# Latent attention with its 32 turns written out, its context prepared at the program's start, and its side work reordered

## The edit

- The context's normalisation, the mask tiles and the constants of the layer move from the layer's start into the program's first block (`LatentContext`), beside the load of `x`. The tiles that were cleared (`probT`, `total`, `v`, and others) are no longer cleared.
- All weights of the layer are loaded at its start, and GpSimd splits those of one pair at a time, two pairs ahead. The copies from tile to tile and the loads within the loop go.
- The loop becomes 32 turns written out. Semaphore targets are constants, and the work for turns that don't exist goes, as do the products for a ninth pair.
- The bound's fourth chunk goes ahead of the fourth chunk of scores, the context's stays behind it. `MT` goes ahead of `product(1)`, and `Y` behind it. `take_context` moves from VectorE to ScalarE. A bound waits only for `q_high`, not `q_low`.
- GpSimd adds 128x512 at a time, two additions where there was one of 128x1024.
- In the prologue KC and VC go ahead of the tokens' transposes, bounds alternate between two pairs of banks, and two of the tokens' four splits move behind the start of the turns.

```diff
-def constants(c):
+def constants(c, early):
...
+        @block.scalar
+        def _(act):
+            made.sync(act)
+            act.dma_start(c.vecs[:], d["vecs"]).then_inc(vecs_in, 16)
+            made.scalar(act, vecs_in)
+        @block.vector
+        def _(dve):
+            dve.wait_ge(ident_ready, 1)
+            made.vector(dve, vecs_in)
...
@@ latent_attention: SyncE
-                with sp.Fori(0, PAIRS // 2 - 1) as g:
...
+                sp.dma_start(w_all[:, 0:1], weights[:, 0:1, 0:2]).then_inc(first_in, 16)
+                sp.dma_start(wv[:], weights[:, :, 2]).then_inc(out_in, 16)
+                sp.dma_start(w_all[:, 1:], weights[:, 1:, 0:2]).then_inc(w_in, 16)
+                sp.dma_start(wo[:], c.dram["L1_wo"].rearrange("j p d -> p j d")).then_inc(out_in, 16)
@@ GpSimd
-                pool.memset(probT[:], 0.0).then_inc(filled, 1)
...
+                    for h in range(2):
+                        sums = total[:, turn % 2, h]
+                        if k == 1:
+                            pool.tensor_tensor(sums, probT[:, 0, h], probT[:, 1, h], ALU.add).then_inc(added[h], 1)
+                        else:
+                            pool.wait_ge(added[h], turn * TPB + k - 1)
+                            pool.tensor_tensor(sums[rows], sums[rows], probT[rows, k, h], ALU.add).then_inc(added[h], 1)
@@ TensorE, prologue
-                norm.wait(pe)
+                use_side(KC, 0)
+                pe.wait_ge(out_in, 32)
+                use_side(VC, 0)
+                norm.tensor(pe)
+                norm.wait_parts(pe, 0)
+                use_side(KL, 0)
@@ TensorE, turns
-                with pe.Fori(0, TURNS // LOOP) as g:
-                    for j in range(LOOP):
...
-                        scores(turn, j, b, u, w, 3)
-                        bound_next(3)
-                        bound_next(4)
-                        beside(V4, 1)
-                        product(turn, b, u, w, 0)
...
-                        scores(turn, j, b, u, w, 4)
-                        beside(Y, -1)
-                        product(turn, b, u, w, 1)
-                        beside(MT, 1)
+                for turn in range(TURNS):
...
+                    if more:
+                        bound(turn + 1, 3)
+                    scores(turn, 3)
+                    if more:
+                        bound(turn + 1, 4)
+                        use_side(V4, turn + 1)
+                    product(turn, 0)
+                    if p + 1 < PAIRS and b < BATCH - 1:
+                        use_side((KC, NKC, VC)[b], p + 1)
+                    scores(turn, 4)
+                    if more:
+                        use_side(MT, turn + 1)
+                    product(turn, 1)
+                    if turn > 0:
+                        use_side(Y, turn - 1)
@@ VectorE, turns: the order of one turn
+                        read_bound(turn + 1, 2)
+                        mix(turn - 1)
+                        scale_keys(turn + 2)
+                        read_bound(turn + 1, 3)
+                        read_bound(turn + 1, 4)
+                        high_queries(turn + 2)
+                        take_lead(turn + 1)
+                        low_queries(turn + 2)
+                        add_result(turn - 1)
```

More of the change, by code:

```diff
@@ L206, in vector, with part @@
             last.then_inc(self.staged[0], 1)
[L207 to L211, removed]
+        self.step = step
+        for b in range(parts if self.split else 0):
+            self.part(dve, b)
+    def part(self, dve, b):
+        self.wait(dve, b)
+        at = slice(b * SEQ, (b + 1) * SEQ)
+        self.step(dve.tensor_copy(self.high[:, at], self.c.normT[:, at]))
+        dve.tensor_tensor(self.low[:, at], self.c.normT[:, at], self.high[:, at], ALU.subtract).then_inc(self.parted, 1)
     def tensor(self, pe):
@@ L1111, in latent_attention @@
-    AHEAD_EXPS, AHEAD_ADDS, AHEAD_PV = 6, 4, 5
+    EARLY = [(KC, 0, 4), (VC, 0, 5), (KL, 0, 7), (Q, 0, 6), (NKC, 0, 2), (NKL, 0, 3), (NQL, 0, 4), (KL, 1, 5), (Q, 1, 7),
+             (V4, 0, 6), (NKL, 1, 2), (NQL, 1, 3), (MT, 0, 7)]
+    SIDES = [(kind, of) for kind, of, _ in EARLY]
+    for turn in range(TURNS + 1):
+        extra = {0: KC, 1: NKC, 2: VC}.get(turn % BATCH)
+        SIDES += [(kind, of) for kind, of, there in (
+            (KL, turn + 2, turn + 2 < TURNS), (NKL, turn + 2, turn + 2 < TURNS), (Q, turn + 2, turn + 2 < TURNS), (SUM, turn - 1, turn > 0),
+            (NQL, turn + 2, turn + 2 < TURNS), (V4, turn + 1, turn + 1 < TURNS),
+            (extra, turn // BATCH + 1, extra is not None and turn // BATCH + 1 < PAIRS and turn < TURNS),
+            (MT, turn + 1, turn + 1 < TURNS), (Y, turn - 1, turn > 0)) if there]
@@ new lines, in _ @@
+                pool.wait_ge(first_in, 16)
+                part_weights(0)
+                part_context(0)
+                part_keys(0)
+                pool.wait_ge(w_in, 16)
+                part_keys(1)
+                part_weights(1)
+                for turn in range(TURNS):
+                    add(turn, 1)
+                    if turn == 0:
+                        pool.tensor_tensor(c.resid[:], c.resid[:], bcast(c.row("L1_bout"), [TILES, None]), ALU.add).then_inc(bias_added, 1)
+                    if turn % BATCH == 1 and turn // BATCH + 2 < PAIRS:
+                        part_weights(turn // BATCH + 2)
+                    add(turn, 2)
+                    if turn + 2 < TURNS:
+                        part_keys(turn + 2)
+                    add(turn, 3)
+                    if turn % BATCH == 2 and turn // BATCH + 1 < PAIRS:
+                        part_context(turn // BATCH + 1)
+                    add(turn, 4)
@@ L1287, in halves, with use_side @@
                     return last
-                def use_side(kind, at, turn, p, b, u, w):
-                    out = side(at)
-                    if kind == KL:
-                        last = project(out, u, 1, norm.parts(b * SEQ, (b + 1) * SEQ))
+                def use_side(kind, of):
+                    out = side(kind, of)
+                    n = at(kind, of)
+                    if n >= len(EARLY):
+                        wait_read(pe, *SIDES[n - 1])
+                    p, b = of // BATCH, of % BATCH
+                    if kind == KL:
+                        if 2 <= of < BATCH:
+                            norm.wait_parts(pe, of)
+                        if b == 0 and p > 0:
+                            pe.wait_ge(w_parted, p + 1)
+                        last = project(out, p, 1, norm.parts(b * SEQ, (b + 1) * SEQ))
@@ L1301, in use_side @@
                         last = halves(out, lambda h: c.pairsum[:, HEAD[h]], lambda h: q_sq[:])
                     elif kind == V4:
-                        pe.wait_ge(out_in, 64 + p * 32)
                         for k in range(TPB):
                             for h in range(2):
-                                at = b * SEQ + k * P + h * D
-                                last = pe.matmul(out[HEAD[h], k * P:(k + 1) * P], c.normT[:, at:at + D], wv[:, u, :], start=True, stop=True)
+                                t = b * SEQ + k * P + h * D
@@ L1308, in use_side @@
+                                last = pe.matmul(out[HEAD[h], k * P:(k + 1) * P], c.normT[:, t:t + D], wv[:, p, :], start=True, stop=True)
                     elif kind == SUM:
-                        pe.wait_ge(added, turn * TPB + TPB + AHEAD_ADDS)
-                        last = halves(out, lambda h: all_one[:], lambda h: total[:, w, h, :])
+                        for h in range(2):
+                            pe.wait_ge(added[h], of * TPB + TPB)
+                        last = halves(out, lambda h: made.all_one[:], lambda h: total[:, of % 2, h, :])
@@ L1311, in use_side @@
                     elif kind == Y:
-                        pe.wait_ge(mixed_ready, turn + 2)
+                        pe.wait_ge(mixed_ready, of + 1)
                         for t in range(TPB):
                             for h in range(2):
-                                last = pe.matmul(out[HEAD[h], t * P:(t + 1) * P], mixedT[:, t * P + h * D:t * P + h * D + D], wo[:, u, :], start=True, stop=True)
+                                last = pe.matmul(out[HEAD[h], t * P:(t + 1) * P], mixedT[:, t * P + h * D:t * P + h * D + D], wo[:, p, :], start=True, stop=True)
@@ L1316, in use_side @@
                     elif kind == MT:
[L1317 to L1318 removed]
+                        pe.wait_ge(top_ready, of + 1)
+                        last = pe.transpose(out[:, 0:P], made.top_wide[:], c.ident[:])
                     elif kind == KC:
[L1320 removed]
+                        pe.wait_ge(w_parted, of + 1)
@@ L1328, in use_side, with bound @@
                     last.then_inc(side_done, 1)
-                def bound(turn, b, u, k, first=False):
+                def bound(turn, k, banks=4):
+                    p, b = turn // BATCH, turn % BATCH
                     if k == 0:
                         pe.wait_ge(k_ready, turn + 1)
```

(154 more changed lines are left out.)

657 lines of the change are left out of this document (245 added, 412 removed).

## What the kernel has to compute

```python
x = x + _L1_xattn_ref(ctx_1024, _layernorm(x), mask, ...)

xn = layernorm(ctx, ln_x_g, ln_x_b)            # context, 4 x 77 x 128
ln = layernorm(latents, ln_l_g, ln_l_b)        # tokens, 4 x 512 x 128
q = heads(ln @ Wq)
k, v = heads(concatenate([xn @ Wkv, ln @ Wkv], axis=1))
sim = einsum('bhid,bhjd->bhij', rmsnorm(q, qn_g) * scale, rmsnorm(k, kn_g))
sim = where(mask, sim, max_neg)
out = einsum('bhij,bhjd->bhid', softmax(sim), v)
return merge(out) @ Wout + bout
```

## The kernel as it stood

| | us |
|---|---|
| median of three runs (lowest, highest) | 2204.07 (2203.53, 2205.39) |
| the profiled execution, its own time | 2210.48 |
| its span in the trace | 2208.6 |
| TensorE busy over the span | 1911.2 (87%) |
| VectorE, ScalarE, GpSimd busy | 1267.7, 853.2, 678.6 |
| TensorE busy in 480 to 640 (inside the loop) | 147.93 of 160 |
| TensorE busy in 960 to 1120 (inside the loop) | 145.04 of 160 |
| second chunk's scores start in two turns that follow each other | 1139.92 and 1161.88 |
| in that turn: third chunk of the bound, `SUM`, `MT` start | 1145.23, 1145.82, 1158.21 |

### One profiled run, no edit

The page is one execution under the profiler, slowest core; times in us unless marked ns, Lnnn a source line. Parts: engine busy times, 40 slices in busy tenths (PEclk is TensorE's granted clock), DMA queues, the critical chain, the costliest instruction groups (busy, mean ns, idle before and its releaser), DMA issues. The chain is left out here.

```text
span 2208.6 us, 35547 instructions
## 1 busy us (share of the span) xinstructions
PE 1911.2 (87%) x12346; PEld 1335.2 (60%) x12346; DVE 1267.7 (57%) x2588; ACT 853.2 (39%) x1278; POOL 678.6 (31%) x458
## 2 busy tenths in 40 slices
PE   4978999479989989998996999959869999969798
PEld 2547999334444444444443788835546789947697
DVE  4755111556656565655665544459779975547533
ACT  2553434245545544554554222225510030045443
POOL 3321110335555564655563011033321222012110
PEclk9997999779999999999998899979979999979899
DMA  1000000100000000000000000000010000000000
GB/s 35 1 15 7 28 19 10 35 0 8 8 2 8 8 2 8 1 8 9 1 3 20 11 19 19 10 17 1 1 30 19 24 29 15 0 20 0 15 20 29
DMA packets 19844, 28.54 MB, mean 13 GB/s; under 512 B 3356, under 2 KB 13497, under 8 KB 19462
## 3 DMA queue, kind: packets, MB, share of 16 engines
q1 hardware_dynamic: 19718, 26.86, 3.9%
HBM read 23.71 MB, written 1.05 MB: 11 GB/s over the span
## 5 line engine op out<-in xcount | busy, mean ns | idle before, releaser
L1253 POOL TENSOR_TENSOR sb_L_total<-sb_L_total,sb_L_probT 128x1024 f32<-128x1024 f32 (+1 forms) x96 | 227.5, 2370 | 127.1 <-ACT sb_L_probT L1527 64.7
L1619 DVE TENSOR_REDUCE sb_L_top_tok<-banks 128x2 f32<-128x1024 f32 x132 | 161.8, 1226 | 81.2 <-PE banks L1339 81.1
L1525 ACT ACTIVATE sb_L_probT<-banks 128x1024 f32<-128x1024 f32 x128 | 130.0, 1015 | 120.1 <-PE banks L1370 112.3
L350 POOL TENSOR_TENSOR sb_L_prob<-sb_L_prob,sb_L_rsum 128x616 f32<-128x616 f32 (+1 forms) x96 | 98.1, 1045 | 227.0 <-DVE sb_L_rsum L566 227.0
L1380 PE MATMUL banks<-sb_L_probT,sb_L_v 128*64 128x512 f32 x520 | 138.2, 611 | 0.0
L1919 DVE SCALAR_TENSOR_TENSOR sb_L2f_hid<-banks,sb_L2f_weight,sb_L2f_hid 128x512 f32<-128x512 f32 x192 | 134.7, 744 | 3.2 <-PE banks L88 1.9
L1018 ACT ACTIVATE sb_L0f_hidden<-banks,sb_L0f_b 128x512 f32<-128x512 f32 x128 | 87.8, 689 | 112.8 <-PE banks L88 111.5
L1046 DVE SCALAR_TENSOR_TENSOR sb_resid<-banks,sb_L0f_weight,sb_resid 128x128 f32<-128x128 f32 x128 | 36.1, 344 | 164.5 <-PE banks L966 163.9
L1249 POOL TENSOR_TENSOR sb_L_total<-sb_L_probT 128x1024 f32<-128x1024 f32 x32 | 76.2, 2380 | 163.7 <-ACT sb_L_probT L1525 163.7
L966 PEld LDWEIGHTS banks<-sb_L0f_w,sb_L0f_hidden 128*128 128x128 f32 x1024 | 119.7, 192 | 2.8
L492 ACT ACTIVATE sb_L_probT<-banks 77x512 f32<-77x512 f32 x160 | 89.9, 590 | 80.7 <-PE banks L402 80.7
(11 more groups left out here) (460 smaller groups left out, 4589.6 us busy)
## 6 DMA issues: line engine op xcount, KB each, us to landing
sb_L2f_w<-L2f_w SPq DMA_DIRECT2D x12, 256.0 KB, 2.6
sb_L2f_w<-L2f_w SPq DMA_DIRECT2D x4, 768.0 KB, 4.3
sb_L1f_w<-L1f_gu SPq DMA_DIRECT2D x8, 336.0 KB, 3.0
sb_L0f_w<-L0f_w SPq DMA_DIRECT2D x8, 259.0 KB, 2.7
sb_L0f_w<-L0f_w SPq DMA_DIRECT2D x8, 256.0 KB, 2.9
sb_L1f_w<-L1f_dn SPq DMA_DIRECT2D x8, 168.0 KB, 2.9
sb_L3f_w<-L3f_w SPq DMA_DIRECT2D x9, 129.0 KB, 2.1
sb_L3f_w<-L3f_w SPq DMA_DIRECT2D x9, 128.0 KB, 2.2
```

The lines of the kernel that those rows point to most:

```text
L350: pool.tensor_tensor(grid, grid, bcast(rsum[:, i % PROBS, half], [None, KEYS]), ALU.mult).then_inc(normed, 1)
L1253: pool.tensor_tensor(sums[rows], sums[rows], probT[rows, k], ALU.add).then_inc(added, 1)
L1525: act.activation(probT[:, k], ps[:, slot:slot + 2, :], ACT.Exp).then_inc(exped, 1)
L1619: ins = dve.tensor_reduce(top_tok[:, :, k:k + 1].rearrange("p h k -> p (h k)"), ps[:, 4:6, :], AX.X, ALU.max)
```

## A guess before measuring

The prediction took TensorE to set the pace in the turns, busy 145 to 148 of 160 us. Jumps 13, turns 30, opening 26 and last turns 12, less 3 for the first block, gave 78 us: 2126 us, between 2100 and 2154.

## On the chip

New time over old: 0.9705, so faster.

The kernel after takes 2141.48 us (four runs, 2141.22 to 2143.38), the kernel before 2204.57 in the four runs beside it. The medians differ by 63 us. The ratio is 0.9705, with an interval from 0.9684 to 0.9726, which is a gain of 60 to 70 us. Predicted were 2126 us, from 2100 to 2154.

What follows compares the result with a forecast made beforehand.

Steps and rivals of the forecast that it cites:

- The turns: Latent layer's turns: bound's wait 0.5 us shorter, another 0.5 us from MT, earlier lead, constant targets; 31 turns, 30 us.
- second half microsecond: Each turn: 0.5 us for MT not waiting for Y's read, a lead ready earlier, and constant wait targets.
- Why only a part of the wait for the maxima went: Ahead of context's bound: VectorE's fourth-chunk read stays behind mix and keys' scaling, so only 0.5 us a turn goes.
- other branch: In the turns: if VectorE's maxima stop being TensorE's last wait, all 41 us go, near 2100 us.
- The jumps: Loop's three jumps back: TensorE's 13.1 us of waiting there goes, 13 us gained.
- The opening: Context's transposes to first scores: most of 20 us normalisation standstill goes, some 8 us by order; 26 us taken.
- The price in the first block: Program's first block: grows by the context's chain, costing some 3 us.
- The last turns: Last two turns: work for turns that don't exist goes, about 12 us of TensorE's time.
- The other side: 32 turns: fetching written-out code loses 4.4 us each, 140 us against 78 gained, 2266 us; given little, slower 0.03.

## Afterwards

### Why the prediction was near in its total and off in most of its parts

The change took 63 us off the median (2204.6 to 2141.5), where 78 were forecast. By the traces, the main causes are two. The latent layer's opening, from its first load to its first scores, went from 66.4 to 34.7 us (-32), for which the program's first block grew by 5. And its 32 turns with what follows them, up to the next layer, went from 712.5 to 667.4 us (-45): 19 from the three jumps back, 15 from the last turns, 14 from 29 ordinary turns, less 3 by which the first turns behind the opening became longer.

**The turns: 30 us forecast, 14 measured. This term missed.** The prediction gave 0.5 us a turn for the bound's fourth chunk one score earlier, and 0.5 for the transposed maxima ahead of the output product, an earlier lead and constant targets. The ordinary turn went from 21.31 to 20.84 us, by 0.47.
- The bound's order measured close to its 0.5: with that alone put back, the turn grew by 0.39 us, and TensorE's wait for the maxima went from 0.8 us a turn to 1.4.
- The transposed maxima's order measured 0.25: with that alone put back, the turn took 21.09 us, and TensorE waited 0.45 us in 16 turns for the read of the output product.
- Constant targets measured less than nothing: the kernel before with its loops written out, and nothing else, had turns of 21.45 us instead of 21.31. TensorE then waits 0.18 us in each turn for ScalarE's square of the keys, as it does in the kernel after, and never in the kernel before.
- The halved additions gave nothing that shows, as forecast: in a kernel with whole ones, which also had the weights' splits out of the turns, the turn took 20.79.
- 21.31 + 0.14 - 0.39 - 0.25 is 20.81, beside the 20.84 measured. The three add up, though the first was measured in the kernel before and the other two in the kernel after.

The step that failed is the second half microsecond, which had no wait behind it that the trace of before showed: a guess for three reorderings together, one of which cost time. The prediction also called 21.96 us "a turn". That is the longest of a pair's four, the one with the context's values; the mean is 21.31.

**Why only a part of the wait for the maxima went: right.** The prediction said that VectorE's read stays behind the chain of sums, logarithm, exponential, `mix` and key scaling. In the kernel after the read starts as the scaling ends, 0.4 us after its chunk lies ready. With the read put ahead of `mix` and the scaling, the wait fell from 0.76 to 0.40 us and the kernel took 2128.6 us. The prediction's other branch, that all 41 us could go, isn't open even then: the read takes 1.23 us, and the scores between bound and context bound about 1.

**The jumps: 13 us forecast, 19 measured.** The prediction took the loop's three jumps back at what TensorE waited there. The 13.1 us were TensorE's standstill, 4.83 us at most for one. But behind a standstill the clock granted to it is 0.50, 1.2 GHz, and matmuls that take 0.40 us take 0.63. A turn with a jump is 6.4 us longer on average, not 4.4. In the whole time the kernel with written-out loops alone gained only 5 to 7 us (ratio 0.9969, 0.9951 to 0.9988), as in its profiled execution the layers behind took 9 us more at a lower granted clock; that part isn't explained, and in the kernel after it is not there (the next two layers take 415.8 us, and 414.5 before). The Trainium skill, "Advanced Engine Details and Errata", section "Control Flow Timing", has a branch at about 51 ns and a compare with a branch at about 108 ns. The standstills in the trace, 4.83, 4.77 and 3.46 us, are far longer than that, so the branch alone doesn't make them. Three packets of instructions land in the first of them, all within its first 1.1 us; what fills the rest no run here has shown.

**The opening: 26 us forecast, 32 measured, by another mechanism.** The prediction saw TensorE stand for 20 us behind the context's normalisation and credited the move of that normalisation with most of them, with 8 for the order of the prologue. The runs show otherwise. With the context prepared at the layer's start and nothing else put back, the kernel took 2141.35 us, as the kernel after: the opening is 6.3 us longer, the first block 5.7 shorter. Without large clears and splits beside it, the chain delays the tokens' statistics by 9.2 us and not by 20.4. With the clears, the weights split at once and whole additions put back too, the statistics were late by 17.7 us, the opening took another 9.2 us, 50.2 in all, and the kernel 2148.8.

The clearing and the splitting run on GpSimd, and hold VectorE's `TENSOR_SCALAR` instructions up. One on 77x4 takes 3.59 us beside the clearing of `probT` and ends with it to 0.02 us, where it takes 0.17 alone. In the trace of before the same instruction takes 3.54 us, and the scaling of the context's rows 8.22 us beside two splits of 128x2048, where it takes 1.11: these two make up some 10 of the 11 us between 20.4 and 9.2. The Trainium skill, "SBUF — State Buffer", section "Who interferes with whom", says that VectorE and GpSimd share a pair of ports, that a `tensor_scalar` can run in a mode that uses it, and that then who issues first has it for its whole instruction. By that rule the small one waits for the clearing's end, and the trace agrees (414.59 and 414.57); that it ran in that mode no run here shows.

The last 16 us, between the 50.2 of that kernel and the 66.4 of before, go with what it still had of the change: keys and values of the context ahead of the transposes, bounds in two pairs of banks, two of the four splits of the tokens later, and no work for a turn that doesn't exist. Of these, 3 us lie ahead of the statistics, where before's splits were also larger and the scaling of the context's rows took 8.22 us and not 4.02. Another 5 lie between statistics and first key projection, and 9 between that and the first scores. In these last 9, TensorE's wait for the squares of the keys fell from 5.2 to 0.4 us and those for the row maxima from 5.5 to 3.2, and a product of 1.9 us over cleared tiles is gone. Which part of the change ended which wait wasn't tried.

**The price in the first block: 3 us forecast, 5 measured.** The first layer's statistics start at 166.5 and not 161.3 us; 4.7 of that is already there when the first block ends. The weights' landing cost 3.4 us of waiting, as the prediction had allowed for without a number.

**The last turns: 12 us forecast, 15 measured.** From the context's bound of the thirtieth turn to the next layer it took 79.5 us before and 64.4 after. TensorE is busy there for 57.5 us and not 70.3: the products of turns that don't exist are gone, 12.8 us as forecast, and with them 2.3 us in which it stood still.

**The other side.** Written-out code could have stalled in each turn for its instructions. No such wait shows. From 480 to 1100 the kernel after loads 45 packets of instructions (0.63 MB), and outside of the opening TensorE's regular waits in the turns are only for the maxima and, below 0.2 us each, for the scaled queries and the square of the keys.

So three terms were put too low (jumps, opening, last turns: 66 us by the traces against 51), and the largest, the turns, too high (14 against 30). These two errors cancel, so that the total came near is in part luck. From the 80 us of these four the traces take off the first block's 5, the 3 us of the first turns behind the opening, and some 2 in the layers behind: 70 us. Of these, 6 are the distance of the profiled execution of before from its median, so that 63 to 65 remain. The range, 2100 to 2154, held the 2141.5.

### What to carry to other kernels

A gain per turn that no wait of the trace stands behind should be entered small or as zero, for it is multiplied by the number of turns: here constant targets brought nothing, and the order of the transposed maxima 0.25 us. A chain that holds up a layer's start should be looked at for instructions that take longer than their size (3.59 us on 77x4) before it is moved: what slows it may be a large GpSimd instruction beside it, and leaving the clears and the large splits out was worth 7 to 10 us here where the move alone was worth nothing. A standstill of TensorE can cost more than its length, as the clock granted behind it can be the lower one: 6.4 us for 4.4 of standstill at the jumps here.

### What the runs showed of the hardware

- A jump back over eight turns of a loop holds TensorE for 3.46 to 4.83 us; with the low clock behind it (0.50), it costs 6.4 on average.
- The same turns without a loop, with constants for registers in the waits, run 0.14 us slower each, with a new wait of 0.18 us for ScalarE. One single turn took 22.5 us. Why stays open.
- On GpSimd a turn's first addition takes 2380 ns as one of 128x1024 and 1279 each as two of 128x512, the later ones 2370 as one and 1406 each as two: 303.7 us against 346.3 in all. No cost of this shows in the turns (20.79 us with whole ones, 20.84 with halved ones).
- A `TENSOR_SCALAR` of 77x4 on VectorE lasts until the GpSimd clearing of 128x5120 beside it ends (3.59 us, alone 0.17). A `TENSOR_TENSOR` of 77x4 beside the same clearing takes 0.15.
- The layers behind the latent one, the same code in all these kernels, took from 412.9 to 420.7 us, with differing granted clocks. A change in one layer can so gain or lose some microseconds elsewhere, and no run here shows by what rule.
